# Gate products with the gate's weights stationary, in a two-layer transformer with experts

## The edit

The gate's weights (16 or 8 columns) become the stationary operand and the transposed tile (128 columns) the moving one, so that the logits come out turned: 16 rows (8 for the rest) of 128 tokens, four tiles beside each other in one bank. Once in four tiles ScalarE copies the 16 x 512 logits to SBUF, and TensorE turns them back with four fp32 transposes, one step later. `gating` and the exponential of it come one step later, and so does expert 0 (9 tiles late). The sums of the same products reach `gating` in the same layout as before.

```diff
--- before.py
+++ after.py
@@ -404,6 +404,7 @@
         self.c_be = ev("c_be", 1)
         self.c_g, self.c_gf = ev("c_gate", 16), ev("c_gate_read", 4)
         self.c_gl, self.c_ge = ev("c_logit", 4), ev("c_gexp", 4)
+        self.c_gc, self.c_gr = ev("c_gate_copied", 4), ev("c_gate_turned", 4)
         self.c_w = ev("c_w", 4)
         self.c_w16, self.c_wt, self.c_wtv = ev("c_w16", 4), ev("c_wt", 4), ev("c_wtv", 4)
         self.c_x, self.c_xe = ev("c_expert", 256), ev("c_expert_add", 256)
@@ -895,16 +896,26 @@
             pe.wait_ge(self.c_tlv, s, t)
             pe.wait_ge(self.c_thv, s, t)
             for c in range(8):
-                pe.go(pe.e.matmul(self.bank(b, 16, j * 16),
+                pe.go(pe.e.matmul(self.bank(b, 128, j * 128, 0, 16),
+                                  self.gw[:, c * 16:c * 16 + 16],
                                   self.pl(P1 + c * 2048 + t * 128, 128),
-                                  self.gw[:, c * 16:c * 16 + 16],
                                   start=c == 0, stop=False))
             for c in range(8):
-                ins = pe.go(pe.e.matmul(self.bank(b, 8, j * 16),
+                ins = pe.go(pe.e.matmul(self.bank(b, 128, j * 128, 0, 8),
+                                        self.gw[:, c * 16:c * 16 + 8],
                                         self.pl(lot(t) + c * 128, 128),
-                                        self.gw[:, c * 16:c * 16 + 8],
                                         start=False, stop=c == 7))
             ins.then_inc(self.c_g.sem)
+
+        def logits_t(q):
+            pe.wait_ge(self.d_auxf, 0, 0)
+            pe.wait_ge(self.c_gc, s, q)
+            for j in range(4):
+                ins = pe.go(pe.e.matmul(
+                    self.bank(4 + q % 2, 16, j * 16),
+                    self.plf(P4 + 5120 + j * 256, 128, 0, 16),
+                    self.idf[0:16, 0:16], start=True, stop=True, is_transpose=True))
+            ins.then_inc(self.c_gr.sem)
 
         def expert(ex, t):
             for nh in range(2):
@@ -957,7 +968,7 @@
                                   self.pl(be16 + nh * 512, 512, 0, 16),
                                   start=True, stop=True)).then_inc(self.c_b.sem)
 
-        lag = 8
+        lag = 9
         for k in range(NT + lag):
             if k < NT:
                 wo2(k)
@@ -965,6 +976,8 @@
                 transposes(k - 3)
             if 0 <= k - 4 < NT:
                 gate(k - 4)
+            if k >= 8 and k % 4 == 0 and k // 4 <= 5:
+                logits_t(k // 4 - 2)
             if k >= lag:
                 expert(0, k - lag)
         for q in range(4):
@@ -1227,7 +1240,7 @@
     def act_experts(self, ac, s):
         lot = lambda t: P4 + (t % 2) * 1024
         wt16 = P4 + 3072
-        for k in range(NT + 8):
+        for k in range(NT + 9):
             if 1 <= k <= NT:
                 self.act_tile_norm(ac, s, k - 1)
             t = k - 3
@@ -1238,7 +1251,15 @@
                     self.pl(lot(t), 1024).rearrange("p (c n) -> p c n", c=8),
                     self.bankb(7).rearrange("p (c n) -> p c n", c=8))
                     ).then_inc(self.c_tlv.sem)
-            kg = k - 4
+            if k >= 7 and k % 4 == 3 and k < 20:
+                q = k // 4 - 1
+                if q:
+                    ac.wait_ge(self.c_gr, s, q - 1)
+                ac.wait_ge(self.c_g, s, 4 * q + 3)
+                ac.go(ac.e.copy(self.plf(P4 + 5120, 512, 0, 16),
+                                self.bank(4 + q % 2, 512, 0, 0, 16))
+                      ).then_inc(self.c_gc.sem)
+            kg = k - 5
             if 0 <= kg < NT and kg % 4 == 3:
                 ac.wait_ge(self.c_gl, s, kg // 4)
                 ac.go(ac.e.activation(
@@ -1618,7 +1639,7 @@
             gb = self.gb.unsqueeze(1).to_broadcast([128, 4, 8])
             w = self.w32[:, q * 32:q * 32 + 32].rearrange("p (t n) -> p t n", n=8)
             dv.wait_ge(self.d_gb, 0, 0)
-            dv.wait_ge(self.c_g, s, 4 * q + 3)
+            dv.wait_ge(self.c_gr, s, q)
             n = dv.own(dv.e.tensor_tensor(l, lg[:, :, 0:8], gb, ALU.add))
             dv.after(n)
             dv.go(dv.e.tensor_tensor(l, lg[:, :, 8:16], l, ALU.add)
@@ -1696,8 +1717,8 @@
                     ).then_inc(self.c_thv.sem)
             if k == 3:
                 bias_rows()
-            if k >= 4 and k - 4 < NT and (k - 4) % 4 == 3:
-                gating((k - 4) // 4)
+            if k >= 8 and k % 4 == 0 and k // 4 <= 5:
+                gating(k // 4 - 2)
             if k >= lag:
                 expert(0, k - lag)
         for ex in range(1, 6):
```

## The computation

```python
x = x + attention_0(layernorm(x), ...)          # causal, 16 heads
x = x + ffn_0(layernorm(x), ...)                # the change is in here
x = x + attention_1(layernorm(x), ...)
x = x + ffn_1(layernorm(x), ...)

def ffn_0(inputs, gate_w, gate_b, expert_w, expert_b):
    x = inputs.reshape(-1, 1024)
    gate_logits = softmax(x @ gate_w + gate_b)          # gate_w: 1024 x 8
    weights = gate_logits * (gate_logits >= 0.1)
    wsum = sum(weights, axis=-1, keepdims=True)
    weights = weights / where(wsum == 0, 1, wsum)
    out = 0
    for e in range(8):
        out = out + weights[:, e:e+1] * (x @ expert_w[e] + expert_b[e])
    return out
```

## Where the time went without the edit

| | |
|---|---|
| three runs | 3663.61, 3669.77 and 3801.67 us, median 3669.77 us |
| the profiled execution's own time | 3685.38 us |
| its span on the slowest core (core 3) | 3683.8 us |
| TensorE, products | 3248.9 us busy, 88% |
| TensorE, weight loads | 1326.7 us busy, 36% |
| VectorE | 2350.0 us, 64% |
| ScalarE | 1953.0 us, 53% |
| granted TensorE clock, core 3, mean | 0.947 |

### One profiled run, no edit

The page is one execution under the profiler, slowest core; times in us unless marked ns, Lnnn a source line. Parts: engine busy times, 40 slices in busy tenths (PEclk is TensorE's granted clock), DMA queues, the critical chain, the costliest instruction groups (busy, mean ns, idle before and its releaser), DMA issues.

```text
span 3683.8 us, 58225 instructions; the slowest of 8 cores (3642.6 to 3683.8 us)
## 1 busy us (share of the span) xinstructions
PE 3248.9 (88%) x22764; PEld 1326.7 (36%) x22764; DVE 2350.0 (64%) x4106; ACT 1953.0 (53%) x2295; POOL 35.8 (1%) x71
## 2 busy tenths in 40 slices
PE   1889989999989999978738999799999899999896
PEld 1333334444443333322323333444444433332223
DVE  2667577544657777757636665865446677777465
ACT  1688753000249899972126887520002599899611
POOL 0000000000000000000000000000000000000000
PEclk9999989999999999998869999899999999999777
DMA  6011014220000110033370000152200011101233
GB/s 147 10 28 28 25 33 83 51 46 1 1 14 22 34 29 22 19 57 68 81 182 19 26 27 22 30 92 42 46 1 1 17 27 32 26 25 26 45 66 120
DMA packets 78471, 153.79 MB, mean 42 GB/s; under 512 B 45138, under 2 KB 45266, under 8 KB 73844
## 3 DMA queue, kind: packets, MB, share of 16 engines
q0 software_dynamic: 8880, 78.79, 12.1%
q1 hardware_dynamic: 69316, 71.28, 6.4%
HBM read 209.94 MB, written 17.30 MB: 62 GB/s over the span
## 4 chain that ended last, share of the span: by engine, by line
PE 61%; DVE 16%; DMA 9%; ACT 8%; issue 4%; SPq 2%; DVEq 0%; ACTq 0%
PE ps L928 21%; PE ps L656 11%; PE ps L747 9%; PE ps L796 9%; ACT pool L1221 5%; DMA z<-pool 3%; DVE pool L1493 3%; DMA pool<-row_sums 3%; SPq L170 2%; PE ps L774 2%; PE ps L654 2%; DMA row_sums<-z 2%; PE ps L1016 2%; PE ps L645 2%; DVE pool L1510 1%
## 5 line engine op out<-in xcount | busy, mean ns | idle before, releaser
L1221 ACT ACTIVATE pool<-ps,negc 128x1024 bf16<-128x1024 f32 (+3 forms) x1664 | 1659.1, 1071 | 300.2 <-DVE pool L1493 130.4
L928 PE MATMUL ps<-pool 128*128 128x512 bf16 x4096 | 908.2, 382 | 12.1 <-DVE xres L1668 12.1
L656 PE MATMUL ps<-pool 128*64 128x512 bf16 (+1 forms) x5992 | 760.9, 343 | 10.1 <-DVE pool L1443 5.1
L747 PE MATMUL ps<-pool 64*128 64x512 bf16 (+3 forms) x3328 | 637.5, 380 | 105.7 <-ACT pool L1221 91.6
L1493 DVE TENSOR_TENSOR pool<-pool 128x1024 bf16<-128x1024 bf16 x960 | 654.6, 684 | 67.5 <-ACT pool L1221 39.1
L796 PE MATMUL ps<-pool 128*64 128x512 bf16 (+3 forms) x3328 | 661.9, 394 | 2.0 <-DVE pool L1501 1.5
L1668 DVE SCALAR_TENSOR_TENSOR xres<-ps,w,xres 128x512 f32<-128x512 f32 x512 | 378.8, 749 | 386.5 <-PE ps L928 386.4
L928 PEld LDWEIGHTS ps<-pool 128*128 128x128 bf16 x4096 | 397.2, 98 | 502.9 <-issue 26.2
L1159 ACT ACTIVATE lnv<-mv,cst 128x2 f32<-128x2 f32 x64 | 19.2, 300 | 929.0 <-DVE mv L1358 929.0
L747 PEld LDWEIGHTS ps<-pool 64*128 64x128 bf16 x3328 | 159.5, 93 | 687.1 <-ACT pool L1221 480.0
L656 PEld LDWEIGHTS ps<-pool 128*64 128x64 bf16 x5992 | 332.4, 111 | 200.4 <-issue 27.8
(11 more groups left out here) (178 smaller groups left out, 2081.1 us busy)
## 6 DMA issues: line engine op xcount, KB each, us to landing
pool<-row_sums SPq DMA_DIRECT2D x256, 128.0 KB, 2.9
pool<-w_exp POOLq DMA_DIRECT2D x16, 2048.0 KB, 16.1
xres<-x SPq DMA_DIRECT2D x16, 1024.0 KB, 43.6
out<-xres SPq DMA_DIRECT2D x16, 1024.0 KB, 5.9
pool<-w_l1qk POOLq DMA_DIRECT2D x16, 512.0 KB, 5.6
pool<-w_l0o POOLq DMA_DIRECT2D x2, 2048.0 KB, 40.0
z<-pool SPq DMA_DIRECT2D x256, 2.0 KB, 1.7
pool<-w_l1v POOLq DMA_DIRECT2D x8, 512.0 KB, 7.3
```

The costliest lines, as they stand in the source:

```text
L656: ins = pe.go(pe.e.matmul(out[64 * h:64 * h + 64], lhsT[:, 64 * h:64 * h + 64], rhs, start=start, stop=stop, tile_position=(0, 64 * h)))
L747: ins = pe.go(pe.e.matmul(self.bank(2 * sl + h, 512 - c0, c0), self.pl(self.kbuf(hp) + kt * 128, 128, 64 * h, 64 * h + 64), self.pl(qc + h ...
L928: ins = pe.go(pe.e.matmul(self.bank(b), self.pl(P1 + c * 2048 + t * 128, 128), self.pl(self.EXPERT_AT[ex] + c * 1024 + nh * 512, 512), sta ...
L1221: ac.go(ac.e.activation(at[:, :, c0:512], src, AF.Exp, bias=self.negc[:, hp % 2:hp % 2 + 1], scale=1.0)).then_inc(self.t_ex[L].sem)
```

## Measured

The edit hardly moved the run time (+0.17%).

| | before | after |
|---|---|---|
| median of 20 runs | 3670.18 us | 3673.28 us |
| ratio to before, 95% interval | | 1.0017 [1.0009, 1.0025] |
| span of the profiled execution, slowest core | 3683.8 us | 3669.9 us |
| granted TensorE clock of that core, mean | 0.947 | 0.960 |

The change costs 6.2 us (0.0017 of some 3667 us), between 3.3 and 9.2 us; the prediction was 3676 us. The two profiled spans stand the other way round, and the mean clock of the slowest core was the lower one before; the 20 runs of each decide, not the two spans. In some executions the cores of one die ran at a lower clock and some per cent longer; the ratios leave such executions out, and where the profile of an experiment caught cores 0 to 3 so, the stage is read from cores 4 to 7 alone.

A forecast was written before the change was run, and what follows sets the result against it. VectorE was taken to set the stage's 6.01 us middle step; gate growth, late start and turning back, less the moved gating, summed to about +4.4 us per sequence, +9 us on about 3667 us: 3676 us, between 3659 and 3694 us.

The forecast's parts named there:

- the stage: Finishes layer 0's output product, prepares tiles for the experts, begins expert 0; passed twice per core; about +4.4 us each sequence.
- late steps: Four steps of the stage without the output product and without TensorE's wait: the gate's growth of about 0.5 us each, 2 us.
- the turning back: Four fp32 transposes, with ScalarE's copy, in the stage: mostly fall into waits, 0.3 us allowed for them.
- The late start: Expert 0 one step later: adds an early step of 4.70 us and expert step of 3.45, removes a middle 6.0: +2.1 us.
- The gating moved behind the last output product: One gating that makes the expert wait 2.2 us moves to where VectorE has time: perhaps -1.5 us.
- The gate's growth in the middle steps: Gate grows about 0.5 us; TensorE's wait hides some 0.25 us; six middle steps lose 0.25 us each, 1.5 us.
- The clock: More moving columns keep TensorE's clock up; expert after a gating 3.6 instead of 5.31 us; some 3 us back each sequence.

## Looking back

### Why the prediction was right in direction and too high in size

The time came to 1.0017 [1.0009, 1.0025] of before, some 6 us more, where about 9 us were forecast (3676 us forecast, 3673.28 us measured). The main cause is what the forecast named: in each sequence the start of expert 0 one step later costs 2.06 us, and the gate's wider moving side 2.07 us, nearly all of it in the stage's late steps. Against them stands a gain of 1.5 us from TensorE's clock, which the forecast kept out of its sum.

**The stage.** From its first output product to the transposes of the experts' weights it takes 128.86 us before and 130.78 us after (means of 16 passes), +1.92 us for each sequence against +4.4 us forecast. With the schedule alone changed, the gate as it was, the stage took 128.22 us; with the new gate too, but most of its moving columns left out, 128.71 us; with all its columns 130.78 us. So the schedule gives 0.64 us, stationary weights with the copy and the turning back cost 0.49 us, and the columns cost 2.07 us.

**The late start, forecast +2.1 us: right.** With the whole change but expert 0 eight tiles late as before, the stage took 128.76 us against 130.82 us on the same cores, 2.06 us less, and the kernel 1.0000 [0.9987, 1.0013] of before. The step added at the front lasts 4.70 us, set by VectorE, and TensorE waits 1.69 us in it for VectorE's copy.

**The gating moved behind the last output product, forecast -1.5 us: right within the sum.** With the schedule alone the stage took 128.16 us in most passes against 127.3 us in the shortest pass before: +0.9 us where 2.1 - 1.5 = 0.6 us were forecast. With the late start at 2.06 us that leaves some -1.2 us for the gating, a difference and not measured alone.

**The gate's growth in the middle steps, forecast +1.5 us for six steps: the term that failed.** The steps did grow, from 6.01 to 6.30 us, as forecast. But ahead of the late steps TensorE waits for VectorE once more, 1.10 us with the schedule alone, and that wait takes up what was lost: the transposes behind it begin 90.75 us after the stage's first product in both kernels (505.13 to 595.88 us with the schedule alone, 508.95 to 599.70 us after). So it is in 10 of the 16 passes after; in the other six they begin 0.4 us later, so that of the 1.5 us some 0.1 us is left in the mean. A delay in one step counts only as far as no later wait takes it up; the forecast added the steps up as if nothing behind them waited for VectorE.

**The late steps, forecast +2 us and 0.3 us for the turning back: right.** From that point to the weights' transposes it is 37.41 us with the schedule alone (595.88 to 633.29 us) and 39.89 us after (599.70 to 639.59 us), +2.48 us. The forecast price of a product, that of a transpose of 128 columns, holds: 8 take 0.45 us (606.48 to 606.93 us), as 16 transposes take 0.89 us. The Trainium skill, in "TensorE: Matmul & The Clock Gate", section "Wait — 56ns, not 53.3ns?", gives 55.6 ns between starts at 128 columns and about 25 ns as the least for narrow ones. By that rule the gate should have grown by about 16 x 30 ns = 0.49 us, an estimate from that page; the trace agrees for the products (0.45 / 8 = 56 ns; before, 0.41 / 16 = 26 ns), but the gate grew by 0.58 us and the transposes ahead of it by 0.10 us.

**The clock, named as the strongest way to the other side but not in the sum: it came, at half the size.** Before, 39 tiles of expert 0 (in 16 passes, a pass being one sequence on one core) took over 3.9 us instead of 3.6 us, at the lower clock, 23 of them behind the waits for a gating and the others among the first two tiles of expert 0, and the mean pass was 1.5 us longer than the shortest; after, none did. The forecast had 3 us for this. Adding ten unused products of 128 columns to each gate of the kernel before, and nothing else, took these drops away (0 in 8 passes) and cost 0.66 us in the stage; taking columns out of the new gate brought them back (17 in 16 passes). So the drops go with the wide products and come back without them; whether by the columns themselves or by the waits that they shorten (behind the gating 2.21 us before, 1.23 us with the unused products) is not shown. But the gain in time does not need them: with the schedule alone 24 drops stayed, and yet 15 of 16 passes took 128.13 to 128.37 us: there waits for VectorE follow a drop and take it up. Before, the last gating ahead of the late steps made TensorE stand 2.21 us, and no such wait followed the expert behind it. The 12 passes in which that expert ran slowly (6.30 us instead of 3.63 us in one that took 130.75 us) took 128.61 us or more; the four others took 127.30 to 127.33 us, though two of them had a drop of 5.31 us at the gating before.

In terms of the forecast, for each sequence: schedule +0.9 us (0.6 forecast), gate, copy and turning back +2.56 us (3.8 forecast), clock -1.5 us (not in the sum), together +1.9 us. Both sequences give 3.8 us, which is within the measured 3.3 to 9.2 us; that the rest is chance is not shown. For the stage the forecast sum, 8.8 us in both sequences, was thus more than twice what was measured. That the whole kernel came nearer to it rests on 2.4 us that no run places, so that this nearness counts as luck and not as a merit of the sum.

### What to carry to other kernels

When a step grows that two engines take turns in setting, add up the growth only from the last point at which TensorE still waits for the other engine; what lies ahead of that wait is free until the wait is used up. A product with few moving columns is cheap only down to about 26 ns (here 16 in 0.41 us), and swapping its operands to 128 columns doubles its price; do this only where TensorE has a wait to fill. Count the clock's drops by place and not by number: here a drop cost time only where no wait behind it was left to take it up.

### What the runs showed of the hardware that was not expected

Where the stationary operand changes between 128 and 16 or 8 columns, about 0.1 us more went by at each side; what causes it no run shows. Ahead of a gate with narrow weights the 16 transposes take 0.99 us instead of 0.89 us, and the second 8 products of the gate, followed by the expert's 128-column weights, take 0.54 us (606.93 to 607.47 us) where the first 8 take 0.45 us. The kernel before with ten such products added shows the same (0.99 us, and 0.65 us for ten products that cost 0.56 us at 56 ns). That is 0.19 us for each gate which the forecast did not have.

With work that nobody reads TensorE ran expert 0's products in the stage at 2.4 GHz on all four cores that were read (3.6 us a tile): ten products of 128 columns for each of 16 tiles, some 0.75 us a tile or 12 us in all, made the stage only 0.66 us longer than the mean pass before, and 2.2 us longer than its shortest. The Trainium skill says in "TensorE: Matmul & The Clock Gate", section "What's actually happening": "the default state is throttled, and activity releases the throttle". The trace agrees: between 540 and 565 us of the first pass the granted clock was 1.00 with those products on core 5, and 0.86 before on core 3.
